# A wait behind each chunk's four gathers, and a count of its own for the fourth

### What is the reference?

```python
# layer 0, attention:     score = q[dst] . k[src];  m = v[src] * softmax over the edges of a node
# layer 1, four times:    msg = relu(x[src] + ea);  agg = segment_sum(msg, dst, num_segments=n)
# layer 2, two times:     msg = h[row] * norm;      out = segment_sum(msg, col, num_segments=n)
# layer 3:                messages = x[src] @ W;    aggr_out = segment_sum(messages, tgt, ...)
x = x + _L0_gnn_ref(h, src, dst, ...)     # h = relu(layernorm(x)) ahead of each layer
x = x + _L1_gnn_ref(h, edge_attr_16, ...)
x = x + _L2_gnn_ref(h, edge_index, ...)
x = x + _L3_gnn_ref(h, edge_index, ...)
```

### What was edited?

The fourth gather of a chunk adds to a count of its own, rest_landed; the first three add to most_landed. Behind the four gathers of a chunk GpSimd waits until most_landed of that chunk is full. What waited on rows_landed waits on rest_landed (GpSimd's tell) or on both (SyncE's copy in the score pass). In the kernel, `wait_alone` is a wait as an instruction of its own on the engine's queue.

```diff
-        rows_landed = [sem(f"rows_landed{r}") for r in range(RING)]
+        most_landed = [sem(f"most_landed{r}") for r in range(RING)]
+        rest_landed = [sem(f"rest_landed{r}") for r in range(RING)]
...
                 def spill(c, r, turn):
-                    wait_alone(sp, "sp", rows_landed[r], (turn + 1) * (16 * J))
+                    wait_alone(sp, "sp", most_landed[r], (turn + 1) * (16 * (J - 1)))
+                    wait_alone(sp, "sp", rest_landed[r], (turn + 1) * 16)
...
                 def tell_rows(r, turn):
-                    pool.wait_ge(rows_landed[r], (before + turn + 1) * (16 * J)).then_inc(rows_ready, 1)
+                    pool.wait_ge(rest_landed[r], (before + turn + 1) * 16).then_inc(rows_ready, 1)
...
                 def body(c, n, pair):
                     for j in range(J):
                         pool.indirect_dma_start(
                             target[:, r, j, :], None, table,
-                            bass.IndirectOffsetOnAxis(ap=idx[:, half, r, j:j + 1], axis=0)).then_inc(rows_landed[r], 16)
+                            bass.IndirectOffsetOnAxis(ap=idx[:, half, r, j:j + 1], axis=0))\
+                            .then_inc(most_landed[r] if j < J - 1 else rest_landed[r], 16)
                         if j == J - 2 and not is_first(c):
                             tell_rows((r - 1) % RING, turn if r >= 1 else turn - 1)
+
+                    wait_alone(pool, "pool", most_landed[r], (before + turn + 1) * (16 * (J - 1)))
```

### What did one profiled run look like?

The page is one execution under the profiler, slowest core; times in us unless marked ns, Lnnn a source line. Parts: engine busy times, 40 slices in busy tenths (PEclk is TensorE's granted clock), DMA queues, the critical chain, the costliest instruction groups (busy, mean ns, idle before and its releaser), DMA issues.

```text
span 9103.1 us, 146989 instructions
## 1 busy us (share of the span) xinstructions
PE 5703.0 (63%) x23750; PEld 4001.6 (44%) x23751; DVE 3030.6 (33%) x7227; ACT 1223.3 (13%) x2511; POOL 6362.8 (70%) x6737
## 2 busy tenths in 40 slices
PE   4666636667787777867787677754455445544555
PEld 2444435634454444544454444433444334433444
DVE  3344464522333123322333133432223122332222
ACT  2111106611111111211111111100000000000000
POOL 2666655467776777767776777757777777767776
PEclk8566758888998899988898898865556555655566
DMA  6888855334443344433443334322222222222222
GB/s 164 239 241 245 246 151 151 111 97 104 105 105 98 103 102 109 107 94 103 105 107 95 102 104 106 102 59 53 54 57 52 54 54 54 56 49 53 54 59 53
DMA packets 948141, 946.65 MB, mean 104 GB/s; under 512 B 414507, under 2 KB 681958, under 8 KB 947556
## 3 DMA queue, kind: packets, MB, share of 16 engines
q0 software_dynamic: 213248, 462.82, 20.1%
q1 hardware_dynamic: 627032, 393.23, 16.1%
q10 hardware_dynamic: 107788, 89.93, 3.0%
HBM read 799.72 MB, written 152.12 MB: 105 GB/s over the span
## 4 chain that ended last, share of the span: by engine, by line
POOL 39%; issue 32%; DMA 16%; PE 7%; DVE 3%; POOLq 1%; SPq 1%; DVEq 0%; ACT 0%; ACTq 0%
POOL rows L784 36%; DMA rows<-node_rows,idx 7%; DMA sums<-kv_rows,idx 7%; POOL sums L784 3%; PE ps_big L1014 3%; PE ps_seg L935 2%; DMA rows<-value_rows_by_edge 1%; POOLq L352 1%; PE ps_big L935 1%; DMA kv_rows<-gate 1%; POOL rows L809 0%; PE ps_mm L959 0%; PE ps_t L1002 0%; SPq L510 0%; PE ps_t L947 0%
## 5 line engine op out<-in xcount | busy, mean ns | idle before, releaser
L784 POOL DMA_INDIRECT rows<-node_rows,idx x5488 | 5335.6, 972 | 1916.1 <-issue 1588.7
L1525 DVE SCALAR_TENSOR_TENSOR onehots<-iota_f,win_base,dst_ch 128x512 f32<-128x512 f32 x1722 | 1294.6, 752 | 4965.4 <-PE ps_seg L935 4724.1
L935 PE MATMUL ps_seg<-rows,onehots 128*128 x6864 | 1532.4, 397 | 1704.8 <-POOLq L775 1525.3
L935 PEld LDWEIGHTS ps_seg<-rows,onehots 128*128 128x128 f32 x6864 | 1341.5, 292 | 1889.0 <-issue 1884.2
L1014 PE MATMUL ps_big<-q_res,ident 128*128 (+1 forms) x1960 | 1161.6, 677 | 827.9 <-POOLq L775 799.6
L935 PEld LDWEIGHTS ps_seg<-onehots 128*128 128x128 f32 x7840 | 1138.1, 209 | 758.2 <-issue 523.9
L935 PE MATMUL ps_seg<-onehots 128*128 128x128 f32 x7840 | 1131.3, 292 | 201.3 <-DVE sums L1545 201.3
L1014 PE MATMUL ps_big<-rows,ident 128*128 (+1 forms) x1960 | 1135.5, 665 | 0.0
L1233 ACT ACTIVATE onehots<-ps_big 128x512 f32<-128x512 f32 x980 | 584.9, 597 | 3355.4 <-PE ps_big L1014 3355.4
L784 POOL DMA_INDIRECT sums<-kv_rows,idx x784 | 762.5, 973 | 379.7 <-issue 215.8
L1014 PEld LDWEIGHTS ps_big<-q_res,ident 128*128 128x128 f32 x1960 | 323.2, 206 | 919.5 <-issue 911.9
(11 more groups left out here) (205 smaller groups left out, 2528.4 us busy)
## 6 DMA issues: line engine op xcount, KB each, us to landing
q_res<-gates_by_edge SPq DMA_DIRECT2D x784, 256.0 KB
rows<-node_rows,idx POOLq DMA_INDIRECT x5488
rows<-dst_padded SPq DMA_DIRECT2D x196, 256.0 KB, 4.4
value_rows_by_edge<-sums SPq DMA_DIRECT2D x196, 256.0 KB, 3.2
gates_by_edge<-gate ACTq DMA_DIRECT2D x196, 256.0 KB
rows<-value_rows_by_edge SPq DMA_DIRECT2D x196, 256.0 KB, 3.2
node_rows<-h_res ACTq DMA_DIRECT2D x49, 448.0 KB
sums<-kv_rows,idx POOLq DMA_INDIRECT x784
```

Source lines behind the costliest of these rows:

```text
L784: pool.indirect_dma_start(target[:, r, j, :], None, table, bass.IndirectOffsetOnAxis(ap=idx[:, half, r, j:j + 1], axis=0)).then_inc(rows_l ...
L935: last = nc.tensor.matmul(banks[u % len(banks)][:, 0:width], onehots[:, u, j, :], rhs(j), start=j == 0, stop=j == J - 1)
L1525: V.scalar_tensor_tensor(onehots[:, u, :, :], of_window_.rearrange("p (a n) -> p a n", a=1).to_broadcast([P, J, P]), win_base[:, ds(w, 1)] ...
```

### How long did it take before?

| | before |
|---|---|
| time, median of 3 | 9098.47 us |
| the profiled execution's own time | 9104.88 us |
| its span | 9103.1 us |
| GpSimd busy (share of the span) | 6362.8 us (70%) |
| TensorE matmul busy | 5703.0 us (63%) |
| VectorE busy | 3030.6 us (33%) |
| ScalarE busy | 1223.3 us (13%) |
| share of the chain that ended last: GpSimd, issue, DMA, TensorE | 39%, 32%, 16%, 7% |
| span from 150 to 1400 us (score pass): DMA share | 0.77 |
| span from 1860 to 5980 us (four passes of layer 1): matmul busy, DMA share | 3092.36 us of 4120, 0.40 |
| span from 5980 to 9100 us (last three passes): matmul busy, DMA share | 1499.46 us of 3120, 0.22 |

### What was expected?

The prediction took GpSimd's gathers to set the pace and added 380 us (last three passes), 700 us (edge passes) and 50 us (score pass), together 1,130 us, for 10,230 us, range 9,700 to 10,650.

### Faster or slower?

Slower: a run takes 20.1% more time than it did.

The kernel with the change takes 10922.78 us (median of 8 runs, 10910.25 to 10932.67) against 9094.19 us before (8 runs of the same comparison): a ratio of 1.2011, 95% interval 1.1998 to 1.2024, so 20% slower, by about 1,829 us. The profiled execution's span is 10925.4 us.

What follows compares the result with a forecast made beforehand.

Steps and rivals of the forecast that it cites:

- GpSimd sets the pace, and the change adds a drained queue per chunk: Gathers from node_rows: 5.0 us per chunk of four, 6,850 us of 9,103; next chunk's first gather waits for the third's landing.
- TensorE would hide none of it: Matmul engine in the gathering passes: it gets its rows later by the same step, so it hides nothing.
- Landing 2.46 us after a gather's start in the last three passes: Last three passes: landing adds 0.0 us a chunk against the 2.5 us between gather starts without a wait.
- Restart of the empty queue, 0.65 us: GpSimd from landing to next gather: 0.65 us estimated, from 0.84 us seen; 380 us over 588 chunks in the last three passes.
- Layer 1 passes, 0.7 us of late landings and 0.65 us of restart per chunk, 1,060 us cut to 700: Four edge passes, 784 chunks: 1,060 us, cut to 700 because the rows favour late landings and a drained queue should land sooner.
- Score pass, 50 us because it was thought bound in part by DMA: Score pass, 196 chunks at about 6.4 us, DMA-bound in part: the change adds 50 us.

### Why the forecast direction was right and its size too small

The main cause: GpSimd starts a gather every 1.25 us only as long as its queue holds gathers that were handed over early. The wait behind the fourth gather empties that queue once per chunk. The next chunk's first gather then starts 2.54 us (landing of the third) plus 0.95 us (restart) after the third gather's start, where the rhythm needs 2.50 us. That is 1.00 us a chunk in the last three passes, 1.13 us in the four passes of layer 1 and 1.80 us in the score pass: 1,824 us in all. With the same counts and the same wait moved three gathers further on, the kernel took 9081.37 us against 9077.18 before; with the wait for the first two gathers only, 9322.84 us; for three, 10922.78 us; for all four, 12763.36 us. A fixed price of a wait at that place could not give such a series.

The forecast had this mechanism and put 1,130 us on it; three terms of its sum were mis-sized. Medians and means of landings and restarts below are over all chunks of the passes named, read from the traces.

- **GpSimd sets the pace, and the change adds a drained queue per chunk: right.** The passes that gather grew by 1,824 us, all of the difference. That TensorE would hide none of it was right as well.
- **Landing 2.46 us after a gather's start in the last three passes: right.** With the change the third gather's landing there is 2.52 us (median). The Trainium skill, DMA: Bandwidth & Descriptors, section Anatomy of one DMA, fits such a DMA as 2.0 us plus its bytes over 436 GB/s, an estimate of 2.15 us for the 64 KB of one gather. The traces agree in kind, since twice the bytes cost little: with the wait for all four gathers the fourth one landed after 2.51 us in the last three passes (64 KB) and after 2.89 us in the score pass (128 KB, medians). But the time from the start of the instruction is longer than the estimate.
- **Restart of the empty queue, 0.65 us: mis-sized.** The rows of before had shown 0.84 us from a slot's release to a gather, and the forecast shaved it because part of that was put down to other waits. It measured 0.95 us in the last three passes, 0.75 of it between the last wait on the queue and the engine's start. With 588 chunks these passes were to lose 380 us and lost 586.
- **Layer 1 passes, 0.7 us of late landings and 0.65 us of restart per chunk, 1,060 us cut to 700: both terms wrong, in opposite directions.** The rows read beforehand favoured late landings, as the forecast suspected. With the change the third gather lands 2.53 us after its start (median; mean 2.64), so landings cost 0.03 to 0.14 us and not 0.7; but the restart is 1.01 us. One such chunk in the chain of waits:

```profile
4921.52 2.56 DMA rows<-node_rows,idx
...
4925.10 0.76 POOL rows L786
```

A chunk lost 1.13 us, less than the 1.35 of the two terms and more than the 0.89 that the cut left: 885 us.

- **Score pass, 50 us because it was thought bound in part by DMA: wrong, by 303 us, the largest miss.** The about 6.4 us a chunk that the forecast gave it is neither the 5.77 us before nor the 7.59 us with the change (averages). Its DMA share was 0.82, but the share does not say what sets the pace. The pass was itself paced by a landing and a restart, as the chain of waits of before shows:

```profile
696.35 5.45 DMA sums<-kv_rows,idx
701.80 0.02 issue
701.82 0.02 POOLq L775
...
702.60 5.57 DMA sums<-kv_rows,idx
708.17 0.02 issue
```

A chunk's fourth gather starts at 696.35 and lands 5.45 us later; the wait that announces the chunk's rows (the tell) stands ahead of the next chunk's fourth gather, which starts 0.80 us after the landing. The first three gathers of that next chunk run inside the landing, so the period is 5.45 + 0.80 = 6.25 us here. Over the pass the median landing is 4.87 us, and 4.87 + 0.80 = 5.67 us is the median chunk (5.68 us). With the change the loop closes over the third gather instead:

```profile
902.24 3.71 DMA sums<-kv_rows,idx
905.96 0.02 issue
905.98 0.02 POOLq L353
...
906.91 0.77 POOL sums L786
```

The landing waited for is shorter (3.71 us here, 4.06 in the median), but two whole steps of GpSimd, 2.50 us, now stand outside it: 2.50 + 3.71 + 0.96 = 7.17 us in this chunk, 7.59 on average. The DMA share fell from 0.82 to 0.64 while the pass became longer. With the wait left out of this pass alone it went back to 1,113 us and the kernel to 10529.93 us. That the emptied queue made the third gather land sooner is not shown: in the run with the wait moved to the tell, where the queue is not emptied, that landing was 3.87 us in the 109 chunks where it can be read.

The three misses, 206 + 185 + 303 us, make up the 694 us between the forecast 1,130 us and the measured 1,824 us.

### What carries over to other kernels?

A wait on an engine that sets the pace costs (time from the awaited work's start to its landing) + (restart of the empty queue) - (time that the engine's queued work still covers), and nothing where this is below zero; so place the wait where enough work has been handed over behind it. Read the restart from any place in the profile where the engine already starts from empty, and take the number as it stands. Price the waits that are already there in the same way: in the score pass before the change the tell had 5.0 us of queued work to cover 4.87 + 0.80 us, so that pass had no slack. Before a pass is called bound by DMA, look in the chain of waits for a loop of landing and restart: a high share alone does not show the bound.

### What did the runs show of the hardware?

A gather of 128 rows costs GpSimd 0.94 us and a gap of 0.30 us when the next is queued, but from an empty queue the next gather began 0.95 us after the landing that released it, with three short queue instructions in between (0.80 us behind the tell alone, in the score pass before). The Trainium skill, DMA: Bandwidth & Descriptors, section Anatomy of one DMA, says that a wait for a semaphore is done by the issuing sequencer before dispatch, and the trace agrees: the wait's queue instructions stand between landing and gather, and 0.75 us follow them.

The landing of the 1 KB rows was not a constant of the transfer. The fourth gather of a chunk of the score pass landed 4.87 us after its start (median) in the kernel before, with the next chunk's gathers started behind it, and 2.89 us where these had to wait until it had landed. The pass's other transfers are spread over a longer time there too, so the runs do not tell which of the two shortens it. The 512-byte rows of the last three passes did not show this (2.53 us before, 2.51 us with the wait for all four).
